# Two transformer layers on one core: the order of token loads, position tables, slot fills, expert work and routing is changed

## The diff under test

- All tokens past the first 1,024 are loaded at the start, behind the first eight tiles and layer 0's weights and ahead of layer 1's weights, with a semaphore of their own; before, this load stood behind the first pass of queries and keys through DRAM.
- GpSimd's first memsets wait until the first tokens are normalised.
- DRAM holds each head's line once. The tables are read from it reversed, in step 0 instead of step 1, and GpSimd turns them round while it splits them (four operations in place of three).
- The slots are filled by a copy from DRAM to DRAM in long runs, behind the loads of a step and one step earlier, instead of from an SBUF tile.
- The middle parts of queries and keys are made by GpSimd instead of VectorE.
- GpSimd's scatters are cut into four groups of eight, with the low parts of steps 5 and 6 between them.
- The experts of layer 0 are done four a step, in steps 5 and 6 (with the last additions in step 7), and the first two parts of layer 1's start move into the last body of layer 0.
- Normalising multiplies by 1/std and adds -mean/std, which is one more small operation a step, and is still done by VectorE.
- In layer 1 the gate comes ahead of the projection, with three buffers, and the routing is cut into pieces that lie at several places of steps 3 to 5 of the layer.

```diff
--- before.py
+++ after.py
...
-    scr_line = nc.dram_tensor("scr_line", (2, H, BLK * (LINE + 1)), F32, kind="Internal").ap()
+    scr_line = nc.dram_tensor("scr_line", (2, H, LINE), F32, kind="Internal").ap()
...
-        query_table = tables[:, 2 * TW:3 * TW].rearrange("p (a c) -> p a c", a=PAIRS)
+        turned_key = tables[:, TW:2 * TW].rearrange("p (a c) -> p a c", a=PAIRS)
+        turned_query = tables[:, 2 * TW:3 * TW].rearrange("p (a c) -> p a c", a=PAIRS)
...
-        eg = [sb(f"eg{u}", [P, SC]) for u in range(2)]
+        eg = [sb(f"eg{u}", [P, SC]) for u in range(3)]
...
+            sp.dma_start(X[:, 2 * ST:NT, :], x_tiles[:, 2 * ST:NT, :]).then_inc(x_last, 16)
...
-                                 bass.AP(tensor=scr_line.tensor,
-                                         offset=scr_line.offset + (a * H + h2) * BLK * (LINE + 1) + BLK - 1,
-                                         ap=[[LINE, BLK], [2 * BLK * (LINE + 1), PAIRS], [1, T]])).then_inc(done, 16)
+                                 bass.AP(tensor=scr_line.tensor, offset=scr_line.offset + (a * H + h2) * LINE,
+                                         ap=[[1, BLK], [2 * LINE, PAIRS], [1, T]])).then_inc(done, 16)

             spread(0)
             load(0)
-            sp.dma_start(X[:, 2 * ST:NT, :], x_tiles[:, 2 * ST:NT, :]).then_inc(x_rest, 16)
             spread(1)
             load(1)

+            x_rows = x.rearrange("b t d -> (b t) d")
+
             def fill_slots(first, rows):

-                sp.dma_start(x_slots[first:first + rows, :].rearrange("(a p) d -> p a d", p=P),
-                             spread_over(ones_sq, [[P, P], [0, rows // P], [1, D]])).then_inc(spare_in, 16)
-
+                sp.dma_start(x_slots[first:first + rows, :].rearrange("(p a) d -> p (a d)", p=P),
+                             x_rows[0:rows, :].rearrange("(p a) d -> p (a d)", p=P)).then_inc(spare_in, 16)
+
+            sp.wait_ge(lines_done, 1)
+            sp.dma_start(scr_line.rearrange("a h c -> h a c"), lines).then_inc(lines_in, 16)
...
-                if s in (1, 2):
-                    fill_slots((s - 1) * B * T // 2, B * T // 2)
                 if s == 0:
-                    sp.wait_ge(lines_done, 1)
-                    for a in range(2):
-                        sp.dma_start(bass.AP(tensor=scr_line.tensor, offset=scr_line.offset + a * H * BLK * (LINE + 1),
-                                             ap=[[BLK * (LINE + 1), H], [LINE + 1, BLK], [1, LINE - 1]]),
-                                     bass.AP(tensor=tables[:].tensor, offset=tables[:].offset + a * LINE,
-                                             ap=[[4 * TW, H], [0, BLK], [1, LINE - 1]])).then_inc(lines_in, 16)
-                if s == 1:
-                    sp.wait_ge(lines_in, 32)
-                    load_table(query_table, 1, query_table_in)
-                    load_table(key_table, 0, key_table_in)
+                    sp.wait_ge(lines_in, 16)
+                    load_table(turned_key, 0, key_table_in)
+                    load_table(turned_query, 1, query_table_in)
                 if s + 2 < NS:
                     load(s + 2)
+                if s < 2:
+                    fill_slots(s * B * T // 2, B * T // 2)
...
+            pool.wait_ge(xn_done, 1)
             for u in range(VB):
                 last = pool.memset(vals[u][:], 0.0)
...
             def low(step):
                 for n, w in enumerate("qk"):
+                    pool.wait_ge(rest_done, 2 * step + n + 1)
+                    pool.tensor_copy(parts[w][:, 1, :], rest[w][:]).then_inc(mid_done, 1)
                     pool.wait_ge(mid_done, 2 * step + n + 1)
                     pool.tensor_tensor(parts[w][:, 2, :], rest[w][:], parts[w][:, 1, :], ALU.subtract).then_inc(lo_done, 1)

...
-            def split_table():
-
+            def backward(t):
+
+                return bass.AP(tensor=t.tensor, offset=t.offset + T - 1, ap=[t.ap[0], [T, PAIRS], [-1, T]])
+
+            def split_tables():
+
+                pool.wait_ge(key_table_in, 32)
+                pool.tensor_copy(key_table, backward(turned_key)).then_inc(table_step, 1)
                 pool.wait_ge(query_table_in, 32)
-                pool.tensor_copy(query_parts[:, 0], query_table).then_inc(table_step, 1)
                 pool.wait_ge(table_step, 1)
-                pool.tensor_tensor(query_table, query_table, query_parts[:, 0], ALU.subtract).then_inc(table_step, 1)
+                pool.tensor_copy(query_parts[:, 0], backward(turned_query)).then_inc(table_step, 1)
                 pool.wait_ge(table_step, 2)
-                pool.tensor_copy(query_parts[:, 1], query_table).then_inc(table_step, 1)
+                pool.tensor_tensor(turned_query, turned_query, backward(query_parts[:, 0]), ALU.subtract).then_inc(table_step, 1)
+                pool.wait_ge(table_step, 3)
+                pool.tensor_copy(query_parts[:, 1], backward(turned_query)).then_inc(table_step, 1)
...
-                elif s + 2 < NS and s != 3:
+                elif s + 2 < NS and s not in (3, 4):
                     low(s + 2)
                 if s == 1:
-                    split_table()
+                    split_tables()
                 if s == 3:
-                    scatter0(0, NT // 2)
+                    scatter0(0, 8)
                     low(s + 2)
+                    scatter0(8, 16)
                 if s == 4:
-                    scatter0(NT // 2, NT)
+                    scatter0(16, 24)
+                    low(s + 2)
+                    scatter0(24, NT)
                     pool.wait_ge(slots0_in, 16 * NT)
                     load_expert(0)
                     load_expert(1)
...
-                dve.tensor_tensor(rstd[:], rstd0[:], newton[:], ALU.mult).then_inc(newt, 1)
+                dve.tensor_tensor(rstd[:, step % 2], rstd0[:], newton[:], ALU.mult).then_inc(newt, 1)
                 dve.wait_ge(newt, 4 * step + 4)
+                dve.scalar_tensor_tensor(out=shift[:, step % 2], in0=moments[:, :, 0], scalar=-1.0, in1=rstd[:, step % 2],
+                                         op0=ALU.mult, op1=ALU.mult).then_inc(normal_at, 1)
+                dve.wait_ge(normal_at, step + 1)
                 for t in range(ST):
-                    last = dve.tensor_scalar(normal_tile(step, t), tokens(step, t),
-                                             moments[:, t, 0:1], rstd[:, t:t + 1], ALU.subtract, ALU.mult)
+                    last = dve.tensor_scalar(normal_tile(step, t), tokens(step, t), rstd[:, step % 2, t:t + 1],
+                                             shift[:, step % 2, t:t + 1], ALU.mult, ALU.add)
...
-                    dve.wait_ge(rest_done, 2 * step + n + 1)
-                    dve.tensor_copy(parts[w][:, 1, :], rest[w][:]).then_inc(mid_done, 1)
...
-                e = 3 * (s - FIRST_EXPERTS)
+                e = AT_ONCE * (s - FIRST_EXPERTS)
                 clip(n, 0)
                 if n >= 2:
                     add_out(n - 2)
                 if e > 0:
-                    add_bias0(e - 1)
+                    add_bias0(e - 2)
                 clip(n, 1)
                 if n:
                     finish(1, n - 1)
...
+                if last:
+                    stream(0)
+                    moments_of(NS)
                 clip(n + 1, 4)
+                if last:
+                    normalise(NS)
...
-            stream(0)
-            moments_of(NS)
-            normalise(NS)
...
+                    if u == 0 and at == 4:
+                        choose_both()
                     if ranks:
                         maxima(m, 2)
                     add_bias(n + u, 1)
...
                         split(s + 2)
                     if not (first and u == 0):
                         finish(1 - u, n + u - 1)
+                    if ranks:
+                        maxima(m, 3)
+                    if u and at == 3:
+                        choose_first()
                     if u and at == 4:
-                        slots1()
+                        places1()
                     if ahead < 2 * NS:
                         stream(ahead - NS)
                         moments_of(ahead)
-                    if ranks:
-                        maxima(m, 3)
                     add_bias(n + u, 2)
+                    if u and at == 4:
+                        slots_of_experts()
                     if ranks:
                         maxima(m, 4)
                         negate(m)
...
                     add_bias(n + u, 3)
                     if ahead < 2 * NS:
                         normalise(ahead)
+                    if u == 0 and at == 5:
+                        blocks()
                     add_bias(n + u, 4)
                     if u and at == 3:
-                        choose()
+                        choose_second()
+                    if u and at == 4:
+                        slots1()
                     if u and at == 5:
-                        blocks_and_weights()
+                        weights1()
...
```

(82 more changed lines are left out.)

60 lines of the change are left out of this document (32 added, 28 removed).

## The program it belongs to

```python
def layernorm(x, eps=1e-5):
    m = mean(x, -1); v = var(x, -1)
    return (x - m) / sqrt(v + eps)

# layer 0; x is 16 x 256 x 128
xn = layernorm(x)
q, k, v = split(xn @ Wqkv0.T)                      # 16 heads of 8
s = clip(q @ k.T / sqrt(8), -10, 10) + causal_mask
a = softmax(s) @ v @ Wout0.T
p = softmax(xn @ wg); idx = argmax(p)              # 8 experts, top 1, 512 tokens each at most
f = p[idx] * (xn @ W[idx].T + b[idx])              # 0 for tokens past the 512th of an expert
x = x + a + f

# layer 1
xn = layernorm(x)
q, k, v = split(xn @ Wqkv1.T + bqkv)
s = q @ k.T / sqrt(8) + pos_bias[offset]           # offsets 0..32, 48, 64, 96, 128, 192 only
a = (softmax(s) @ v) * sigmoid(xn @ Wgate.T + bgate) @ Wout1.T + bout
top_w, top_i = top_k(xn @ gate_w + gate_b, 2)      # 8 experts, top 2, no limit
f = sum(softmax(top_w)[j] * (gelu(xn @ w1[top_i[j]] + b1[top_i[j]]) @ w2[top_i[j]] + b2[top_i[j]]) for j in (0, 1))
g = gelu(xn @ ws1 + bs1) @ ws2 + bs2               # shared expert
x = x + a + f + g
```

## The kernel as it stood

| | us |
|---|---|
| time, median of 3 runs | 1103.54 (1099.23 to 1104.59) |
| the profiled execution, its own time | 1102.16 |
| span of the profile | 1100.4 |
| busy TensorE (PE) | 830.8 (76%) |
| busy VectorE (DVE) | 614.5 (56%) |
| busy ScalarE (ACT) | 328.5 (30%) |
| busy GpSimd (POOL) | 282.1 (26%) |

### One profiled run, no edit

One profiled execution on the slowest core, in us unless ns is written; L12 is line 12 of the kernel. 1 busy time (PEld: TensorE's weight loads), 2 busy tenths in 40 slices (PEclk: granted clock), 3 DMA queues, 4 the chain that ended last, 5 costly groups with the idle time before them and its releaser, 6 DMA issues.

```text
span 1100.4 us, 25895 instructions
## 1 busy us (share of the span) xinstructions
PE 830.8 (76%) x10514; PEld 622.1 (57%) x10514; DVE 614.5 (56%) x1358; ACT 328.5 (30%) x525; POOL 282.1 (26%) x282
## 2 busy tenths in 40 slices
PE   2176797658954687777899786879777999999980
PEld 1053675436742456555676464666545888887650
DVE  6376668737563377777726777685852222222342
ACT  2052444325422022222212221323232333333330
POOL 5120135643144031201000000577200000001775
PEclk9587888879886568888877897787988999999995
DMA  4968984747216432625041321532011666664222
GB/s 111 202 132 93 222 182 99 173 99 171 62 40 143 107 77 70 126 60 116 3 74 46 60 60 29 121 90 79 20 50 29 188 190 191 192 190 125 72 79 71
DMA packets 113968, 116.76 MB, mean 106 GB/s; under 512 B 12035, under 2 KB 100560, under 8 KB 110800
## 3 DMA queue, kind: packets, MB, share of 16 engines
q1 hardware_dynamic: 106448, 98.58, 38.6%
q0 software_dynamic: 7424, 16.79, 5.4%
HBM read 66.18 MB, written 48.75 MB: 104 GB/s over the span
## 4 chain that ended last, share of the span: by engine, by line
PE 44%; DVE 21%; issue 10%; POOL 10%; DMA 8%; SPq 5%; ACT 1%; DVEq 0%; POOLq 0%; ACTq 0%
PE psN L1483 11%; POOL tables L606 5%; PE psS L1446 5%; PE psS L1680 5%; PE psS L1673 4%; DMA tables<-in_L_ffn_w 4%; PE psN L1865 4%; POOL x_slots L509 3%; DVE granules L919 3%; DVE rden L676 3%; PE psS L1684 2%; DVE wide_all L912 2%; PE psA L1416 2%; PE psA L1395 2%; DMA X<-in_L_attn_x 2%
## 5 line engine op out<-in xcount | busy, mean ns | idle before, releaser
L1307 ACT ACTIVATE wide_all<-wide_all 128x1024 f32<-128x1024 f32 x80 | 84.5, 1057 | 269.4 <-DVE wide_all L912 252.4
L919 DVE TENSOR_REDUCE granules<-psS 128x16 f32<-128x1024 f32 x80 | 97.8, 1223 | 112.2 <-PE psS L1680 87.7
L1483 PE MATMUL psN<-wide_all,vals 128*32 128x192 f32 (+3 forms) x2048 | 132.8, 333 | 26.3 <-issue 14.1
L666 DVE SCALAR_TENSOR_TENSOR wide_all<-wide_all,cap 128x1024 f32<-128x1024 f32 x80 | 100.1, 1267 | 56.8 <-ACT wide_all L1214 56.4
L606 POOL DMA_INDIRECT tables<-y_slots,slots_at x64 | 60.9, 952 | 254.2 <-DMA y_slots<-tables 235.0
L1483 PE MATMUL psN<-wide_all,ones_pad 128*32 128x192 f32 (+3 forms) x2048 | 124.1, 324 | 0.0
L1446 PE MATMUL psS<-qs,ks 48*64 48x256 bf16 (+7 forms) x2048 | 112.8, 251 | 14.5 <-DVE wide_all L912 5.6
L1446 PEld LDWEIGHTS psS<-qs,ks 48*64 48x64 bf16 (+1 forms) x2048 | 91.1, 116 | 44.4 <-issue 20.0
L1673 PE MATMUL psS<-ks,qs 48*64 48x128 bf16 (+3 forms) x1024 | 59.8, 262 | 73.5 <-DVE granules L919 66.8
L1214 ACT ACTIVATE wide_all<-psS 128x1024 f32<-128x1024 f32 x80 | 81.3, 1024 | 73.7 <-PE psS L1446 73.4
L1673 PEld LDWEIGHTS psS<-ks,qs 48*64 48x64 bf16 x1024 | 48.8, 123 | 92.1 <-DVE granules L919 73.7
(11 more groups left out here) (242 smaller groups left out, 1137.3 us busy)
## 6 DMA issues: line engine op xcount, KB each, us to landing
tables<-in_L_ffn_w SPq DMA_DIRECT2D x80, 256.0 KB, 3.1
qs<-scr_q SPq DMA_DIRECT2D x32, 384.0 KB
ks<-scr_k SPq DMA_DIRECT2D x32, 384.0 KB
scr_q<-q_parts SPq DMA_DIRECT2D x32, 192.0 KB
scr_k<-k_parts SPq DMA_DIRECT2D x32, 192.0 KB
tables<-x_slots SPq DMA_DIRECT2D x40, 128.0 KB, 2.3
y_slots<-tables SPq DMA_DIRECT2D x40, 128.0 KB, 3.0
scr_q<-q_parts SPq DMA_DIRECT2D x32, 128.0 KB
```

Source lines behind the costliest of these rows:

```text
L666: dve.scalar_tensor_tensor(out=to, in0=to, scalar=CLIP_LO, in1=top, op0=ALU.max, op1=ALU.min).then_inc(clipped, 1)
L919: dve.tensor_reduce(out=granules[:, 16 * i:16 * (i + 1)], in_=psS[0][:].rearrange("p a (g c) -> p (a g) c", c=BLK), axis=AX.X, op=ALU.max) ...
L1307: act.activation(probs[i], probs[i], ACT.Exp).then_inc(exp_done, 1)
L1483: last = pe.matmul(psN[u][VW * g:VW * (g + 1), to:to + width], stationary, probs[i][:, from_:from_ + width], start=(k == 0 and b == 0 and ...
```

## Timing with the edit

Change in run time: -3.8%.

| | before | after |
|---|---|---|
| time, median of 4 runs, us | 1104.07 (1099.23 to 1106.47) | 1060.85 (1058.57 to 1065.35) |
| ratio after / before | | 0.9619, 95% interval 0.9573 to 0.9665 |
| the profiled execution, its own time, us | 1102.16 | 1058.57 |
| span of the profile, us | 1100.4 | 1056.7 |
| busy TensorE / VectorE, us | 830.8 / 614.5 | 814.8 / 605.0 |

The change made the kernel 3.8% faster. To see where, I put both traces on one scale: the start of VectorE's operation that writes `heads`, which ends the attention of one sequence, 16 times in each layer.

The account below looks back on a forecast made before the run. No one engine was taken to bound the kernel where the change acts; TensorE idled 5 to 20 us at a time. Gaps of 5 + 11 + 7 + 9 + 15 + 4 = 51 us, less 7, gave 1060 us, between 1040 and 1082.

Parts of the forecast that it names:

- The front, 5 us for the memsets held back and 11 us for the load: Kernel start: 5 us back from a 6.69 us newton operation beside GpSimd's memsets, 11 us from the 15.24 us third load.
- Two gaps in which TensorE waited for no engine ("issue" pieces), half of them, 7 us: Where shifted lines are written and read back: pieces of 8.32 and 5.75 us, half regained with 2.6 MB less written.
- The low parts between the scatters, 9 us: Layer 0: 9 us of TensorE's 12.3 us wait for the first expert's slots, behind 32 scatters that stood behind a low part.
- The seam, 15 us: Layer 0's last reciprocal to layer 1's first projection, 22.6 us: 15 us regained, gathers being done by then with four experts a step.
- The middle casts, the gates and the routing, 4 us together: Middle parts on GpSimd, earlier gates and cut routing: 4 us gained together.
- The 7 us taken off for new waits: Deducted from the 51 us sum, as some gain turns into other waits: step order is fixed and VectorE still normalises.
- The blocks at the end: End of the kernel: forecast not to change.

## Afterwards

### Why the prediction was right

The total was right, in good part by luck: 1060 us were forecast and 1060.85 measured. The prediction added up TensorE's gaps (51 us) and took off 7 us for new waits. Within the sum two misses cancelled: layer 0's attention, for which 7 + 9 us were forecast, lost 2.8 us, and layer 1's attention, for which 4 us were, gave 20.0 us.

The main causes of the outcome are two, which make 35.5 of the 43.7 us of span gained. The first score matmul starts at 46.17 us instead of 61.67, since the third load of tokens is issued at the start and GpSimd's memsets are held back: with both put back the kernel took 1073.5 us. And layer 1's attention takes 382.2 us instead of 402.2, which comes for the most part from the cut routing and the middle casts on GpSimd together: with the old gate and maxima orders alone the kernel took 1061.1 us, with the routing uncut and the casts on VectorE as well 1076.4 us. The seam between the layers gave 10.0 us, and the rest 1.0 us.

- **The front, 5 us for the memsets held back and 11 us for the load: right.** 15.5 us, of which 12.7 reach the end. VectorE's small operation takes 0.17 us instead of 6.68. GpSimd's memsets now delay the second step instead, so that its tokens are normalised 4.2 us earlier and not 6.35; those of the third load are normalised 15.7 us earlier. So the two shares are about 4 and 11.5 us by the trace; no run put back one alone. In the kernel before, the small operation ended at 13.8 us, with the last of six memsets in a row. The Trainium skill's page "SBUF — State Buffer" (section "Who interferes with whom") says that VectorE and GpSimd share a pair of ports as a lock, which a VectorE `tensor_scalar` can need when it runs in a two-port mode. The trace agrees in that the operation was held while GpSimd worked; that it was held over all six and not just one is not in that section, and the mode itself is seen in no run.
- **Two gaps in which TensorE waited for no engine ("issue" pieces), half of them, 7 us: not seen in the time.** Both are gone. But GpSimd's four table operations now meet VectorE's small bias operations, one of which took 4.17 us instead of 0.34, and TensorE waits 10.3 us behind them. At the fifth sequence the gain was 15.6 us, no more than at the first score (15.5 us). Whether the smaller traffic removed the two gaps was not tested. With the bias operations moved to a later step the kernel took 1054.3 us, with times from 1047.8 to 1059.6 that reach into those of the changed kernel.
- **The low parts between the scatters, 9 us: wrong.** The first expert needs all 32 scatters, and from the first to the last of them it still took 56.1 us, before 57.8. The step took a wait as if its releaser would come earlier by the change in order; the releaser came earlier only by what the front had gained, and TensorE, which was 25.4 us ahead at the tenth sequence, waited 21.1 us for it instead of 12.3. The prediction also did not see that two of its terms work against each other: the middle casts moved to GpSimd stand between the same scatters. With the casts back on VectorE the scatters took 52.3 us and the first expert's product began 3.6 us earlier. Behind it the changed kernel lost 5.2 us more up to the last sequence; with three experts a step that stretch took 62.1 us instead of 69.2.
- **The seam, 15 us: right in kind, too large.** The prediction measured it from a reciprocal that it called the last of layer 0 (310.52 us); it is the last but one. On that scale 22.6 us became 16.4, a gain of 6.2 us; from the last heads of layer 0 to the first of layer 1 the gain is 10.0 us. The gathers are done by then, but VectorE adds the experts' results to the first tokens ahead of its last clip, and these are in the chain. With three experts a step, and the gathers and first tokens behind the step, layer 1's first heads came 8.2 us later; the kernel took 1067.9 us, 7.1 us more, with times that overlap.
- **The middle casts, the gates and the routing, 4 us together: the term that was furthest off.** Layer 1's attention gave 20.0 us. With its gate order, its order of the maxima, its routing and the casts all put back it took 399.8 us, so these four parts hold 17.6 of them. The sum has no term for one of them, the fourth unit's maxima ahead of the streamed tokens on VectorE, and gives the others 4 us without a working. The clock did the larger part: over the first twelve sequences the same 4,124 matmuls took 281.5 us before and 268.8 us after, 12.7 of the 20 us. And the earlier gates, counted as a gain, are a loss. With the old gate order alone put back the kernel took 1047.8 us, 13.1 us less (9 us by the ratios to the kernel before). The traces show why: the gate's matmuls then lie in a gap in which TensorE otherwise idles up to 4.4 us for the maxima. With both orders old it took 1061.1 us, as much as with both new.
- **The 7 us taken off for new waits: too few.** The new wait of 10.3 us, the 8.8 us by which the wait for the first expert grew and the 13.1 us of the gates are each more than that; they were met by layer 1's gain, which had not been seen.
- **The blocks at the end: unchanged, as said.** From the last heads to the end it is 271.2 us before and 270.2 after.

What stays open: the places of the gate, the projection and weighing's first part were only put back together, so the 13.1 us are not split between them. The routing and the casts were put back together only beside the old orders; alone, neither made a difference in the time that can be told (1063.1 us with the routing uncut; 1058.5 us with the casts on VectorE, where layer 0 won what layer 1 lost). And the order of scatters and low parts was judged by the traces, not by a run.

### What to carry to other kernels

A wait of TensorE costs a second time where the granted clock is lower behind it: compare the busy time of the same number of matmuls in two traces before counting idle time alone. In a fixed order of instructions, a matmul that depends on nothing new is filler; taking it out of a gap to spare its own short wait can open a longer one. Before a gain is taken from a wait, ask whether its releaser comes earlier, or only the engine that waits. And when work moves to another engine, look for the chain there that it will lengthen.

### What the runs showed of the hardware

- The clock of TensorE after a short idle time: it did 80 matmuls in the 8 us behind an idle time of 4.39 us, at a granted clock of 0.50, and 140 in 8 us at 1.00 where the idle time just before was 0.75 us (and one of 2.67 us earlier, with a clock of 0.66 from 647 to 652 us). Groups of the same sixteen fp32 matmuls took 1.12 and 0.69 us. The Trainium skill's page "TensorE: Matmul & The Clock Gate" (section "What's actually happening") names just two states, 1.2 and 2.4 GHz; both windows of 8 us show one of them.
- VectorE blocked by GpSimd: operations on 3x128 numbers took 1.80, 1.90, 4.17 and 1.92 us beside GpSimd operations of 1.96, 2.02, 4.05 and 1.89 us, and the same four 0.21 to 0.34 us alone. Two clips of 128x1024 took 7.78 us beside GpSimd's table operations and 2.35 us elsewhere. A table operation of GpSimd is therefore a stop of VectorE as well.
- Reading a table reversed cost GpSimd nothing that shows: with reversed lines a copy of 128x2048 numbers took 1.96 us and the two casts 2.02 and 1.89 us, the casts in the plain order 1.89 us before; the subtraction took 4.05 us, before 4.91. Those with reversed lines ran beside small operations of VectorE, so the differences are not the order's alone.
